# Moving a state copy, two taps and a projection within the mixer's units, and adding the attention output tile by tile

## The edit

In the mixer: ScalarE does the first taps of both x tiles of unit 0 ahead of the first SiLU; VectorE copies the first state in unit 0 ahead of the convolutions; in the units with s % 4 = 1 TensorE projects x tile 2 behind the output product and the sum of squares, and VectorE gates ahead of that tile's convolution. In attention the attention output of the first two token tiles is added in two steps, with one step "max" between them.

```diff
         after(attention_steps, ("project", 0), 4, ("normalize", 0))
+        next_max = next(i for i, (step, _) in enumerate(attention_steps) if step == "max" and i > attention_steps.index(("normalize", 0)))
+        attention_steps.insert(next_max + 1, ("normalize", 1))
         last_steps = list(attention_steps)
-        after(last_steps, ("normalize", 0), 3, ("apply", 0))
+        after(last_steps, ("normalize", 1), 3, ("apply", 0))
...
-        at_normalize = attention_steps.index(("normalize", 0))
+        at_normalize = attention_steps.index(("normalize", 1))
...
# ScalarE, mixer_steps
+                    if s == 0:
+                        for tile in early + late:
+                            tap(tile)
                     for tile in early + late:
                         if tile[0] == "x":
-                            tap(tile)
+                            if s > 0:
+                                tap(tile)
                             silu(tile)
                             skip_term(tile)
...
# TensorE, mixer_steps
-                    for tile in early:
-                        project_in(tile)
+                    if s % T != 1:
+                        for tile in early:
+                            project_in(tile)
                     if s >= 1:
                         out_part(s - 1)
                         sum_squares(s - 1)
+                    if s % T == 1:
+                        for tile in early:
+                            project_in(tile)
...
# VectorE, mixer_steps
-                    for tile in early:
-                        if tile[0] == "x":
+                    if s == 0:
+                        grow_state(s)
+                    if s % T != 1:
+                        for tile in early:
+                            if tile[0] == "x":
+                                convolve(tile)
+                    gated(s)
+                    if s % T == 1:
+                        for tile in early:
                             convolve(tile)
-                    gated(s)
-                    if s % T < T - 1:
+                    if 0 < s and s % T < T - 1:
                         grow_state(s)
...
# VectorE, attention
-            def add_attention(p_):
+            def add_attention(p_, tiles=None):
...
-                for t in range(2 * p_, 2 * p_ + 2):
+                for t in range(2 * p_, 2 * p_ + 2) if tiles is None else tiles:
                     link(v.tensor_tensor(xb[:, t, :], projected(t), xb[:, t, :], ALU.add))
                     norm_stats(3, t)
...
                     elif step == "normalize":
-                        add_attention(0)
+                        add_attention(0, (n,))
```

## The program it belongs to

```
# mixer, per row: 32 heads of 64, state of 128, a convolution of 4 taps
proj = einsum(x, W_in)                        # gate z | x, B, C | dt
hBC  = silu(conv4(x, B, C) + conv_b)
h_t  = exp(dt*A) * h_{t-1} + (dt*x_t) B_t     # scan over 512 tokens
y    = h_t C_t + D * x
g    = y * silu(z)
g    = g * rsqrt(mean(g*g) + eps) * norm_w
out  = einsum(g, W_out)
# attention, per row: 16 heads, ALiBi and causal mask
y    = softmax(q k / 4 + bias) v
x    = x + y W_o                              # then layer norm, router, experts
```

## Baseline

| | |
|---|---|
| time before, median of 3 runs | 1298.58 us (1298.52 to 1301.24) |
| the profiled execution | 1299.52 us, span 1297.7 us |
| mean granted TensorE clock | 0.969 |
| PE (TensorE matmul) busy | 1131.1 us (87%) |
| DVE (VectorE) busy | 885.7 us (68%) |
| ACT (ScalarE) busy | 657.6 us (51%) |
| POOL (GpSimd) busy | 556.6 us (43%) |

### Its profile

How to read it: one execution, slowest core, us unless ns; L and a number is a source line. 1 busy time by engine, 2 the same in 40 slices (tenths; PEclk the granted TensorE clock), 3 DMA queues, 4 the chain that set the end, 5 groups by cost and what they waited for, 6 DMA issues and landing times.

```text
span 1297.7 us, 24599 instructions
## 1 busy us (share of the span) xinstructions
PE 1131.1 (87%) x8487; PEld 723.2 (56%) x8487; DVE 885.7 (68%) x1850; ACT 657.6 (51%) x1575; POOL 556.6 (43%) x725
## 2 busy tenths in 40 slices
PE   5799989989999988999999988989999889889930
PEld 3355567665555566665555566655555666654510
DVE  3677886656877875657878865658777766662427
ACT  4655524667455525667555346666555246522630
POOL 1255571210477841210776922202777612144760
PEclk9899999999999999999999999999999999889975
DMA  8465643300343323101533333002433536076889
GB/s 339 151 212 178 191 137 94 82 3 26 102 149 130 109 66 99 33 7 42 161 119 109 100 78 99 2 22 82 131 120 106 189 114 208 2 252 201 156 193 327
DMA packets 120138, 159.57 MB, mean 123 GB/s; under 512 B 11632, under 2 KB 82928, under 8 KB 119280
## 3 DMA queue, kind: packets, MB, share of 16 engines
q1 hardware_dynamic: 106384, 131.73, 32.7%
q0 software_dynamic: 9216, 19.98, 5.9%
q10 hardware_dynamic: 4416, 6.29, 1.3%
HBM read 104.55 MB, written 40.83 MB: 112 GB/s over the span
## 4 chain that ended last, share of the span: by engine, by line
PE 47%; DVE 19%; ACT 11%; issue 9%; POOL 8%; DMA 5%; SPq 0%; POOLq 0%; DVEq 0%; ACTq 0%
PE bank L1197 11%; DVE pool_c L1713 6%; PE bank L1239 5%; PE bank L1116 4%; ACT joint L854 3%; PE bank L1429 3%; PE bank L1386 3%; PE bank L1414 3%; POOL joint L2229 2%; PE bank L1233 2%; ACT pool_c L815 2%; PE bank L1349 2%; PE bank L1218 2%; DMA acc<-pool_b,target 2%; PE bank L1516 2%
## 5 line engine op out<-in xcount | busy, mean ns | idle before, releaser
L1197 PE MATMUL bank<-xm,joint 128*128 128x512 f32 x544 | 268.1, 617 | 18.8 <-DVE pool_c L1713 12.9
L2229 POOL TENSOR_TENSOR joint<-joint 128x512 f32<-128x512 f32 x128 | 164.1, 1283 | 200.7 <-DVE joint L1729 197.7
L1713 DVE SCALAR_TENSOR_TENSOR pool_c<-bank,params,pool_c 128x511 f32<-128x511 f32 (+2 forms) x216 | 161.6, 748 | 87.2 <-ACT pool_c L815 81.3
L1197 PEld LDWEIGHTS bank<-xm,joint 128*128 128x128 f32 x544 | 98.7, 195 | 122.3 <-issue 93.2
L1914 DVE TENSOR_REDUCE nmax<-bank 128x1 f32<-128x384 f32 (+3 forms) x176 | 109.7, 638 | 61.7 <-PE bank L1387 60.9
L1239 PE MATMUL bank<-wout,pool_c 128*128 128x256 f32 x512 | 121.8, 381 | 3.4 <-DVE pool_c L1754 3.4
L854 ACT ACTIVATE joint<-bank,dt_ 128x64 f32<-128x64 f32 x512 | 112.1, 343 | 22.9 <-PE bank L1116 22.5
L1239 PEld LDWEIGHTS bank<-wout,pool_c 128*128 128x128 f32 x512 | 95.7, 190 | 36.1 <-issue 21.7
L2223 POOL DMA_INDIRECT xslot<-xrow,slots x96 | 96.0, 1000 | 25.8 <-issue 22.1
L824 ACT ACTIVATE pool_c<-pool_c 128x512 f32<-128x512 f32 x64 | 40.3, 629 | 115.8 <-DVE pool_c L1713 115.8
L982 ACT ACTIVATE pool_c<-bank 128x512 f32<-128x512 f32 (+1 forms) x156 | 83.3, 551 | 18.2 <-PE bank L1416 16.2
(11 more groups left out here) (276 smaller groups left out, 2382.4 us busy)
## 6 DMA issues: line engine op xcount, KB each, us to landing
pool_b<-dA_rows SPq DMA_DIRECT2D x64, 256.0 KB, 3.4
pool_b<-dec_rows SPq DMA_DIRECT2D x96, 128.0 KB, 3.7
joint<-pool_b SPq DMA_DIRECT2D x96, 128.0 KB, 2.4
acc<-xrow SPq DMA_DIRECT2D x13, 640.0 KB, 6.7
joint<-dA_rows SPq DMA_DIRECT2D x32, 256.0 KB
dA_late<-dA_rows SPq DMA_DIRECT2D x32, 256.0 KB
joint<-acc SPq DMA_DIRECT2D x32, 256.0 KB, 7.0
xslot<-xrow SPq DMA_DIRECT2D x16, 321.0 KB, 5.2
```

Source lines behind the costliest of these rows:

```text
L1197: last = mm(bank[:, :], win[:, k, col:col + P], xm[:, k, :], start=(k == 0), stop=(k == KD - 1))
L1713: ins = v.scalar_tensor_tensor(out=cv[:, n:L], in0=bank[:, 0:L - n], scalar=convw[:, ci, TAPS - 1 - n:TAPS - n], in1=cv[:, n:L], op0=ALU.m ...
L2229: M_ready.inc(p.tensor_tensor(M[u % 2][:, hs_, :], Lx[:, hs_, :], cbm[:, c * P:(c + 1) * P].unsqueeze(1).to_broadcast([P, 4, P]), ALU.mult))
```

## Timing with the edit

The kernel now needs 0.75% more time.

| | before | with the change |
|---|---|---|
| time, median of 4 runs each | 1299.34 us (1298.52 to 1301.24) | 1309.66 us (1306.65 to 1311.22) |
| ratio, 95% interval | | 1.0075 (1.0061 to 1.0089) |
| the profiled execution | 1299.52 us, span 1297.7 us | 1306.65 us, span 1304.8 us |
| PE / DVE / ACT / POOL busy | 1131.1 / 885.7 / 657.6 / 556.6 us | 1129.8 / 898.4 / 659.4 / 560.4 us |

The kernel became 10.3 us slower (1309.66 - 1299.34).

The account below looks back on a forecast made before the run. TensorE, almost never idle while the mixer projects for the next head group, was taken as the bound; second units +6.8, first group -0.4 and attention -1.8 gave +4.6, so 1303 us, range 1295 to 1309.

Parts of the forecast that it names:

- The place: Mixer, second unit of each group: what TensorE waits for sits there, and a delay is not made up before the end.
- The wait moves to the squares: Mixer, second unit: TensorE's 0.67 us convolution wait becomes 0.7 us for ScalarE's squares, ahead of the sum of squares.
- The tap 0.85 us later: Mixer, second unit: ScalarE's first tap of the third x tile starts 0.85 us later; +6.8 us over two units, four rows.
- Its convolution, SiLU, skip term, gate and scaling follow in order: Mixer, second unit: after the late tap these follow on VectorE and ScalarE; the next projection already waits 0.31 us for scaling.
- The first group: Mixer, first group: early copy and taps remove waits, the later projection takes this back through the squares; -0.4 us, four rows.
- Attention: Score product behind both tiles' sums: splitting brings its maximum about 1.1 us forward, the next unchanged; 0.45 a row, -1.8 us.
- The rival, that ScalarE's slack hides the later tap: Mixer and attention: later tap hidden, 0.87 and 0.45 us gained four times, 5.3 us, time 1293; faster given 0.15.
- The sum: Whole kernel: 6.8 - 0.4 - 1.8 = +4.6 us, about 1303 us, range 1295 to 1309; slower given 0.68.

## Afterwards

### Why the prediction had the direction right and the size too small

**The measured cause.** A row of the mixer has 16 units, numbered 0 to 15, four to a group of heads, and the change puts TensorE and VectorE into a new order in the second unit of each group that still projects x tiles for the next: units 1, 5 and 9. The kernel lost 10.3 us because VectorE's gating (the product of a unit's output with the SiLU of its gate) now stands there ahead of the convolution of x tile 2. The gating waits for GpSimd's sum of two halves, starts beside GpSimd's next product and then takes 1.74 us in place of 0.68, and the convolution, the SiLU, the scaling and the next projection start that much later. With the convolution alone put back ahead of the gating the time was 1298.80 us against 1297.44 before; with the projection alone put back it stayed at 1309.16. With the projection put back and GpSimd's product held until the gating was done, it fell from this to 1298.32, although VectorE's order stayed the new one: so most of the loss is the length of the gating (units 1, 5 and 9 then lose 3.0 us over the four rows in place of 15.8). The late projection has a cost too, which this one covers: with both orders put back the time was 1288.50, with only the projection late 1298.80.

**The place: right.** The prediction put the loss into the second unit of each group, where a delay is not made up. From unit start to unit start, these units lose 15.8 us over the four rows. Of this, 0.6 comes back in unit 12 of rows 1 and 2 each.

**The wait moves to the squares: right.** With the output product first, TensorE was to wait 0.7 us for ScalarE's squares ahead of the sum of squares; it waits 0.88 in unit 5 of row 1.

**The tap 0.85 us later: right, but not what set the time.** Counted from the unit's start, the first tap of x tile 2 came 0.95 us later in that unit. With VectorE's order put back, the late projection costs 0.88 us in each of the units 5 and 9, 7.0 over the four rows where 6.8 was forecast. In the changed kernel the end of the gating comes later still and covers it, so the direction came out right by a delay that another one hides.

**The step that failed: "Its convolution, SiLU, skip term, gate and scaling follow in order".** It let the convolution start when the tap was done. The diff puts the gating between the two on VectorE, and the prediction gave it neither a wait nor a duration there. The first tap of unit 5 in row 1 was done at 393.35 and the convolution started at 393.69, with the end of the gating; in unit 9 of row 0 it was 148.10 and 150.16. So a unit costs 1.18 us in place of 0.85, and the third group's unit (unit 9) in rows 0 to 2 costs 2.9 to 3.4: units 5 and 9 together 15.1 us where 6.8 stood. The trace of before held the warning: 20 of its 64 gatings already took about 1.74 us, each beside a GpSimd product, and the others 0.66 to 0.82, under one mean of 1025 ns.

**The first group: wrong sign, by the same step.** For unit 1 the prediction set the gain of the early state copy and the early taps against the later tap: -0.4 over four rows. Measured +0.7. TensorE's waits of 1.06 us for the copied state and 1.53 us for a convolution are gone in row 1; a wait of 1.65 us for the squares and the long gating stand in their place. With the convolution put back ahead of the gating, the unit gained 0.12 to 0.14 us a row, 0.5 together, near what was forecast; with the projection put back as well, 1.00 a row.

**Attention: right sign, too small.** Adding the attention output tile by tile was forecast to bring 1.8 us, 0.45 a row; alone it brought 2.9 (0.9978, 0.9969 to 0.9988), 0.97 to 0.99 in each of rows 0 to 2. The maximum behind the first sum came 1.1 us forward, as forecast: the score product's wait for it fell from 1.47 to 0.38 us in row 0. The next score product stood 0.42 us sooner, near the 0.45 counted, but from the one after it 0.98 stayed.

**The rival, that ScalarE's slack hides the later tap, did not hold:** with only the projection late, no unit hid it, 0.88 us each in units 5 and 9.

**The sum.** Forecast 6.8 - 0.4 - 1.8 = +4.6 us, 1303; measured +10.3, 1309.66, just above the range's end of 1309. That it came this near is luck in part: in the profiled execution the three units lost 15.8 us where 6.4 was forecast, and attention gave back 5.2 where 1.8 was forecast.

### What to carry to other kernels

When a diff moves an instruction ahead of another on the same engine, write down what the moved one waits for and when that comes, before following the one behind it. Look at the spread of a group's durations, not at its mean: here the gating took two sizes by what ran beside it, and the move put twelve gatings from one into the other. A change of several parts is best timed in parts: here the early copy, the early taps and the split attention sum made the kernel 0.7% faster when the two orders of the second unit were left as they were (1288.50 us, 0.9931).

### What the runs showed of the hardware that was not expected

VectorE's gating, which multiplies two operands in SBUF, and GpSimd's product, which also reads two, do not run at once: started 0.07 to 0.09 us behind the product, the gating ends some 0.55 us after the product does (1.74 us from start to end, of which the product still takes 1.19), and held apart it takes 0.69. It goes the other way too: in unit 12 of each row the product started 0.16 us behind the gating, and took 1.63 to 1.64 us where the other 124 took 1.26 to 1.28, while the gating took 0.67. Timeline of the changed kernel, row 0:

```profile
173.97 0.67 DVE L1764 TENSOR_TENSOR pool_c<-xn,pool_c 128x512 f32<-128x512 f32 x1
174.13 1.63 POOL L2245 TENSOR_TENSOR joint<-joint 128x512 f32<-128x512 f32 x1 [0.59 <-DVE joint L1739]
```

The Trainium skill, SBUF — State Buffer, section "Who interferes with whom", says that a VectorE instruction with two inputs in SBUF contends with a GpSimd instruction that reads SBUF; this trace agrees, with 1.74 against 0.68 us. The same page, section "SBUF: two separate sides", says that whichever starts first keeps the shared ports for its whole instruction and the other is blocked; this trace agrees, as the one that started second is the longer one in both cases, 1.74 and 1.63 us.

In a wait of 2.68 us on TensorE, in unit 9 of row 2, the granted clock fell to the lower of its two levels, 1.2 GHz (0.50 of 2.4). The row behind the wait, of the changed kernel:

```profile
717.98 1.11 PE L1122 MATMUL bank<-consts,pool_c 128*128 128x128 f32 x4 [2.68 <-DVE pool_c L1723]
```

Windows over that stretch (us, then busy us and count of PE, PEld, DVE, ACT, POOL, then the granted clock as a share of 2.4 GHz, DMA share, GB/s):

```profile
717.00:719.00 2.00, 1.02 (x4) 0.71 (x4) 1.82 (x5) 1.01 (x2) 1.70 (x2) 0.58 0.24 85
719.00:724.00 5.00, 5.00 (x30) 4.64 (x30) 3.00 (x5) 3.09 (x12) 2.56 (x4) 0.50 0.09 34
724.00:731.00 7.00, 7.00 (x34) 3.54 (x34) 5.01 (x9) 4.09 (x12) 4.35 (x4) 0.99 0.48 159
```

Unit 10 became 1.85 us longer there. The waits of 2.66 us in row 0 and 2.70 in row 1 had no such effect on the distance from unit 10 to 11 (+0.03 and +0.02), so one of three like waits in this trace cost time. In the kernel with the projection alone put back, the clock fell in the same place, in a wait of 2.69 us, and unit 10 became 0.31 us longer.
